# One matmul a head instead of two half-width ones in the diagonal term of a state-space layer

## The chip, the cores and the metric

The kernel runs on one NeuronCore of a Trainium2 chip. The metric is the device time of one execution in microseconds (us), as the median of several runs.

## The reference

The reference is one layer of a sequence model on 32 sequences of 512 tokens with 256 channels: a Mamba-2-like mixer and a mixture-of-experts feed-forward part, each with a layer norm before and behind it and a residual. What matters here is the mixer's state-space sum, which is computed in float32. Per head h it is

```python
Lmat = jnp.exp(segsum(Adt))                                   # decay from token s to token l, 0 above the diagonal
Y_diag = jnp.einsum('bcln,bcsn,bhcls,bcshp->bclhp', Cr, Br, Lmat, xdt)   # inside a chunk
Y_off  = jnp.einsum('bcln,bchpn,bhcl->bclhp', Cr, states_prev, jnp.exp(Acs))  # from the state before it
```

With 8 heads of 64 channels. The reference takes chunks of 64 tokens; the sum doesn't depend on the chunk's length, and the kernel takes 128.

## The kernel before, in words

The 32 sequences are pipelined: one loop iteration does the mixer of one sequence, the feed-forward part of the sequence before it, and the entry (norm, query projection, rotary embedding) of the next one. Around 30 such steady iterations lie a lead, a `first` iteration without feed-forward part, a `tail` without entry, and a `drain` with the feed-forward part alone. In each block the order of the instructions on every engine is written out by hand; TensorE (PE) runs the lists `first()`, `iteration()`, `tail()` and `drain()`. PSUM banks go round in three rings: three banks "a" (tiles `apb`) for the mixer, two "f" (`fpb`) for the feed-forward part, one "p" (`ppb`) for the entry, and two accumulators `acc`.

Of the mixer, each iteration does for each of the four 128-token chunks c, on these engines:

- SyncE's queue broadcasts rows of cumulated decays into `seg[:, c % 2]` (128 tokens x 8 heads x 128 tokens); GpSimd (POOL) masks them, ScalarE (ACT) takes the exponential, VectorE (DVE) multiplies by `CBs`, the product of C and B (L1167). That gives the stationary operands of `diagonal(c)`.
- `diagonal(c)` on PE (the matmul is L1577) multiplies, head by head, the 128 x 128 block of `seg` with the 64 columns of `xdt` that belong to the head, and writes 64 columns of one bank, `yd`.
- DVE adds `yd` and the part from the state (L1191, L1193), POOL adds and gates (L622, L623), PE transposes (`y_by_channel`), and `project_out` follows.

Most other matmuls of PE are "split": float32 values are held as a rounded high and a low part (type float32r), and `split_mm` (L1443) makes three matmuls of each product. `diagonal`, `CB` (L1547), `cumulate` (L1518 to L1520), `state` (L1567) and `from_state` (L1560) take float32 as it is; the program runs each float32 matmul as two pairs of a weight load (LDWEIGHTS) and a MATMUL, so that the 16 matmuls of one `diagonal(c)` are 32 pairs in the trace. `logits` (L1492, L1494) multiplies 128-column stationary blocks with moving operands only 32 and 16 columns wide. `down(j)` (L1631) is the feed-forward part's second projection; `down(10)` waits for POOL's split of the hidden values (`hidL`, L652).

Of the kernel before, what the change touches and what calls it, by code (L numbers as in the profile page):

```python
# [12 lines left out]
P = 128  # L13
# [19 lines left out]
def build(nc, x, wq_t, wzx_t, conv_w, conv_b, dt_bias, a_log, d_param, npw, ngw, wo_t,  # L33
# [6 lines left out]
    with ctx:  # L40
        def sb(name, shape, dt=fp32):
            return ctx.enter_context(nc.sbuf_tensor(name, shape, dt))
# [44 lines left out]
        xdt = sb("xdt", [P, 2, DI])  # L87
        xdec = sb("xdec", [P, 2, DI])
        xD, ysp = sb("xD", [P, 2, DI]), sb("ysp", [P, DI])
        seg = sb("seg", [P, 2, HS, P])  # L90
# [1316 lines left out]
        def _(pe):  # L1407
# [9 lines left out]
            def slot(name):  # L1417

                part, n = way.plan.where[name]
                w = len(BANKS[part])  # L1420
                if n >= w:
                    s, k = out_of(way.plan.slots[part][n - w][0], way.plan)
                    pe.wait_ge(sem[s], now(s, k) if SEM[s][3] else k)
                elif part != "p":
                    old = way.before if part in way.before.slots else way.plan
                    s, k = out_of([slot[0] for slot in old.slots[part][n::w]][-1], old)
                    pe.wait_ge(sem[s], k)
                return way.bank(name)

            def read_out(name):  # L1430
                s, k = out_of(name, way.plan)
                pe.wait_ge(sem[s], now(s, k) if SEM[s][3] else k)

            def fill(name, ins):
                part, n = way.plan.where[name]
                ins.then_inc(sem[f"{part}_for_{way.plan.slots[part][n][1]}"], 1)
# [132 lines left out]
            def diagonal(c):  # L1569
                b = slot(f"yd{c}")  # L1570
                read_out(f"xt{c}")
                pe.wait_ge(sem["m_ready"], c + 1)
                for h in range(HS):
                    hs = slice(h * PD, (h + 1) * PD)
                    for n in range(2):
                        ls = slice(n * P // 2, (n + 1) * P // 2)
                        ins = nc.tensor.matmul(b[ls, hs], seg[:, c % 2, h, ls], xdt[:, c % 2, hs], start=True, stop=True)  # L1577
                fill(f"yd{c}", ins)

            def y_by_channel(c):  # L1580
# [80 lines left out]
            def first():  # L1661
                begin("first", "pa")
                consts(); weights_split(1, 2); project_z(0, 0); project_z(0, 1); project_z(1, 0)
                project_z(2, 0); project_z(1, 1); project_z(3, 0); project_x(4); project_x(5); project_x(0)
                project_z(2, 1); project_x(1); cumulate(); project_x(2); settled("ad_ready"); project_x(3)
                project_z(3, 1); x_by_token(0); CB(); x_by_token(1); B_by_token(); state(0); diagonal(0)
                state(1); from_state(1); diagonal(1); x_by_token(2); from_state(2); state(2); x_by_channel(0)
                y_by_channel(0); diagonal(2); x_by_token(3); weights_split(3); project_out(0)
                settled("a_out_ACT", "xdec_ready"); y_by_channel(1); project_q(0); project_out(1)
                from_state(3); y_by_channel(2); x_by_channel(1); diagonal(3); project_q(1); settled("xn_ready")  # L1670
                settled("m_ready"); project_out(2); settled("p_out_DVE"); y_by_channel(3); h_by_channel(0)
                project_out(3); settled("p_out_ACT"); settled("a_out_DVE", "yg_ready"); h_by_channel(1)
                settled("qn_ready")
                weights_split(*range(4, len(SPLIT)))
                assert not open_
# [117 lines left out]
```

## Time and profile before

| | |
|---|---|
| median of 3 runs | 3134.47 us (3129.83 to 3137.47) |
| the profiled execution's own time | 3137.47 us |
| its span, first to last instruction | 3135.8 us |
| busy in the span | PE 98%, PE weight load 84%, DVE 75%, POOL 65%, ACT 62% |
| granted PE clock, mean | 0.99 |

Durations in the profile are those of single instructions from issue to end. PE's matmuls overlap, so that the distance from one start to the next says more of what an instruction costs than its duration does.

### The profile page before, as it was taken

What the parts mean: (1) busy time and instruction counts of PE and PEld (TensorE: products, weight loads), DVE (VectorE), ACT (ScalarE), POOL (GpSimd) and SP (SyncE); (2) the same over time, 40 slices, a digit from 0 to 9 for tenths busy, and PEclk for the clock granted to TensorE, in tenths of its full rate; (3) what the DMA queues carried; (4) which work ended last, traced back from release to release, by engine and by line L of the source; (5) the groups of instructions that cost most, each with busy time, mean ns of one, the idle gap of its engine ahead of it and who ended that gap; (6) DMA issues with size and microseconds to landing.
All of it is one profiled execution on the core that took longest, in us unless ns stands there. A gap on an engine that the chain in (4) does not pass through costs nothing.

```text
span 3135.8 us, 66479 instructions
## 1 busy us (share of the span) xinstructions
PE 3058.7 (98%) x21696; PEld 2624.5 (84%) x21696; DVE 2360.5 (75%) x5104; ACT 1934.2 (62%) x4149; POOL 2041.9 (65%) x2311
## 2 busy tenths in 40 slices
PE   5799999999999999999999999999999999999997
PEld 4688888888888888888888888888888888888876
DVE  5877877777777777777777777777777778777762
ACT  5566666666666566666666666666666666656562
POOL 2477666677666677666677666776666776666774
PEclk8899999999999999999999999999999999999998
DMA  3123222222222222222222222222222122222221
GB/s 125 41 69 89 74 76 66 67 67 88 74 65 69 70 72 81 78 68 61 73 78 78 81 67 58 67 87 78 78 66 62 67 88 74 81 61 67 68 82 41
DMA packets 143435, 227.37 MB, mean 73 GB/s; under 512 B 18976, under 2 KB 88352, under 8 KB 143392
## 3 DMA queue, kind: packets, MB, share of 16 engines
q1 hardware_dynamic: 126496, 210.06, 20.4%
q0 software_dynamic: 16896, 16.78, 4.1%
q8 instruction: 22, 0.36, 0.0%
q14 instruction: 21, 0.17, 0.0%
HBM read 174.87 MB, written 35.13 MB: 67 GB/s over the span
## 4 chain that ended last, share of the span: by engine, by line
PE 68%; POOL 24%; issue 2%; DMA 1%; DVE 1%; ACT 0%; POOLq 0%; SPq 0%; DVEq 0%; ACTq 0%
PE fpb L1443 25%; PE apb L1443 16%; PE acc L1631 13%; POOL hidL L652 5%; POOL hid L647 5%; POOL xD L622 3%; PE apb L1452 3%; PE apb L1577 2%; POOL zs L623 2%; PE apb L1567 2%; POOL rstd L583 1%; PE apb L1560 1%; PE ppb L1443 1%; POOL qrot L596 1%; POOL seg L607 1%
## 5 line engine op out<-in xcount | busy, mean ns | idle before, releaser
L652 POOL TENSOR_TENSOR hidL<-hid,hidH 128x512 fp32r<-128x512 f32 x384 | 546.2, 1422 | 239.3 <-ACT hidH L914 231.5
L1130 DVE SCALAR_TENSOR_TENSOR xc<-apb,cw,xc 128x511 f32<-128x511 f32 (+2 forms) x576 | 427.9, 747 | 70.3 <-ACT xc L827 42.1
L1631 PE MATMUL acc<-WDH,hidH 128*128 128x256 f32 x1536 | 458.2, 298 | 5.5 <-POOLq L654 4.7
L914 ACT CAST hidH<-hid 128x512 fp32r<-128x512 f32 x384 | 236.5, 616 | 368.2 <-POOL hid L647 310.2
L1631 PE MATMUL acc<-WDH,hidL 128*128 128x256 f32 x1536 | 432.3, 281 | 0.0
L1631 PE MATMUL acc<-WDL,hidH 128*128 128x256 f32 x1536 | 431.6, 281 | 0.0
L647 POOL TENSOR_TENSOR hid<-hid,cb 128x512 f32<-128x512 f32 x256 | 348.2, 1360 | 38.0 <-DMA cb<-c_row 13.4
L1249 DVE TENSOR_TENSOR hid<-hid,fpb 128x512 f32<-128x512 f32 x384 | 261.1, 680 | 142.4 <-PE fpb L1443 138.9
L1443 PE MATMUL fpb<-fTh,UH 128*128 128x512 f32 x768 | 336.4, 438 | 0.0
L1443 PE MATMUL fpb<-fTh,GH 128*128 128x512 f32 x768 | 319.5, 416 | 0.0
L845 ACT ACTIVATE seg<-seg,acs 128x128 f32<-128x128 f32 x1024 | 313.6, 389 | 8.9 <-ACT cb L895 5.7
L1631 PEld LDWEIGHTS acc<-WDH,hidH 128*128 128x128 f32 x1536 | 290.3, 189 | 26.7 <-POOLq L654 10.8
L1443 PE MATMUL fpb<-fTh,GL 128*128 128x512 f32 x768 | 304.8, 397 | 0.0
L1443 PE MATMUL fpb<-fTh,UL 128*128 128x512 f32 x768 | 303.8, 396 | 0.0
L1443 PE MATMUL fpb<-fTl,GH 128*128 128x512 f32 x768 | 303.7, 395 | 0.0
L1443 PE MATMUL fpb<-fTl,UH 128*128 128x512 f32 x768 | 302.5, 394 | 0.0
L1631 PEld LDWEIGHTS acc<-WDL,hidH 128*128 128x128 f32 x1536 | 290.8, 189 | 12.8 <-issue 7.2
L903 ACT ACTIVATE hid<-fpb 128x512 f32<-128x512 f32 x384 | 228.9, 596 | 115.5 <-PE fpb L1443 75.4
L1631 PEld LDWEIGHTS acc<-WDH,hidL 128*128 128x128 f32 x1536 | 290.2, 189 | 0.0
L622 POOL TENSOR_TENSOR xD<-xD,xdt 128x512 f32<-128x512 f32 x128 | 209.4, 1636 | 23.5 <-DVEq L1196 23.4
L827 ACT ACTIVATE xc<-apb,cbv,cw 128x512 f32<-128x512 f32 x192 | 149.2, 777 | 112.2 <-PE apb L1443 68.4
L1167 DVE TENSOR_TENSOR seg<-seg,CBs 128x1024 f32<-128x1024 f32 x128 | 166.0, 1297 | 43.1 <-ACT seg L845 33.6
(195 smaller groups left out, 8604.4 us busy)
## 6 DMA issues: line engine op xcount, KB each, us to landing
seg<-acs_row SPq DMA_DIRECT2D x128, 512.0 KB, 4.2
cb<-c_row SPq DMA_DIRECT2D x512, 128.0 KB, 2.9
xsP<-in_x SPq DMA_DIRECT2D x32, 512.0 KB, 3.7
xc<-qrot SPq DMA_DIRECT2D x32, 512.0 KB, 3.4
xc<-in_x SPq DMA_DIRECT2D x32, 512.0 KB, 4.4
out<-xc SPq DMA_DIRECT2D x32, 512.0 KB, 2.9
out<-xn POOLq DMA_DIRECT2D x32, 512.0 KB, 6.0
ZL_loaded<-in_wzx_t SPq DMA_DIRECT2D x2, 512.0 KB, 4.5
```

The lines of the kernel that those rows point to most:

```text
L622: own.do(G.tensor_tensor(xD[:, c % 2, :], xD[:, c % 2, :], xdt[:, c % 2, :], ALU.add))
L647: G.tensor_tensor(hid[:, j % 2, :], hid[:, j % 2, :], cb[:, r % 2, :], ALU.mult).then_inc(sem["routed_ready"], 1)
L652: own.do(G.tensor_tensor(hidL[:, j % 2, :], hid[:, j % 2, :], hidH[:, j % 2, :].bitcast(fp32), ALU.subtract))
L827: A.activation(xc[:, b, :], way.bank(f"xc{b}")[:], ACT.Identity, bias=cbv[:, b:b + 1], scale=cw[:, b, TAPS - 1:TAPS]).then_inc(sem["conv_f ...
L845: ins = A.activation(seg[:, c % 2, h, :], seg[:, c % 2, h, :], ACT.Exp, bias=acs[:, 0, c * HS + h:c * HS + h + 1])
L903: own.do(A.activation(hid[:, j % 2, :], way.bank(f"G{j}")[:], ACT.Silu))
L914: A.copy(hidH[:, j % 2, :], hid[:, j % 2, :]).then_inc(sem["hidden_high"], 1)
L1130: ins = V.scalar_tensor_tensor(xc[:, b, s:], src[:, 0:T - s], cw[:, b, TAPS - 1 - s:TAPS - s], xc[:, b, s:], ALU.mult, ALU.add)
L1167: V.tensor_tensor(seg[:, c % 2, :, :], seg[:, c % 2, :, :], CBs[:, c, :].unsqueeze(1).broadcast_to([P, HS, P]), ALU.mult).then_inc(sem["m_ ...
L1249: own.do(V.tensor_tensor(hid[:, j % 2, :], hid[:, j % 2, :], way.bank(f"U{j}")[:], ALU.mult))
L1443: ins = nc.tensor.matmul(dst, l, r, start=n == 0, stop=n == total - 1)
L1631: ins = nc.tensor.matmul(dst, l[:, w, tk], r[:, j, :], start=j == 0 and t % 2 == 0 and n == 0, stop=j == HB - 1 and n == 2, skip_group_che ...
```

## The change

`diagonal(c)` made two matmuls for each head: the stationary operand's first 64 columns into the output's partitions 0 to 63, and its other 64 columns into the partitions 64 to 127, both against the same moving operand. Now one matmul takes all 128 columns. The values are the same; one `diagonal(c)` has 8 matmuls instead of 16. Nothing else is changed.

```diff
                 pe.wait_ge(sem["m_ready"], c + 1)
                 for h in range(HS):
                     hs = slice(h * PD, (h + 1) * PD)
-                    for n in range(2):
-                        ls = slice(n * P // 2, (n + 1) * P // 2)
-                        ins = nc.tensor.matmul(b[ls, hs], seg[:, c % 2, h, ls], xdt[:, c % 2, hs], start=True, stop=True)
+                    ins = nc.tensor.matmul(b[:, hs], seg[:, c % 2, h, :], xdt[:, c % 2, hs], start=True, stop=True)
                 fill(f"yd{c}", ins)
```

## Rows read from the trace of the kernel before

**Rows 1.** The page: busy time by engine, share of the span, instructions.

```profile
PE 3058.7 (98%) x21696; PEld 2624.5 (84%) x21696; DVE 2360.5 (75%) x5104; ACT 1934.2 (62%) x4149; POOL 2041.9 (65%) x2311
```

**Rows 2.** Busy time by stretch: length, five engines (instructions), clock, DMA share, GB/s.

```profile
62.94:152.80 89.86, 68.82 (x442) 53.78 (x442) 74.07 (x139) 48.66 (x108) 40.80 (x48) 0.86 0.12 42
...
152.80:2984.10 2831.30, 2828.99 (x20290) 2435.37 (x20289) 2183.55 (x4752) 1786.03 (x3857) 1906.36 (x2158) 1.00 0.24 72
...
2984.10:3135.80 151.70, 129.40 (x835) 109.74 (x833) 70.48 (x154) 66.47 (x130) 85.87 (x88) 0.91 0.25 64
```

**Rows 3.** Instructions grouped by line and shape: count, busy us, mean ns, idle before.

```profile
L1577 PE MATMUL apb<-xdt,seg 128*64 128x64 f32 x4096 | 148.0, 225 | 2.4 <-DVE seg L1167 2.4
...
L1577 PEld LDWEIGHTS apb<-xdt,seg 128*64 128x64 f32 x4096 | 130.4, 138 | 38.4 <-issue 34.3
...
L1547 PEld LDWEIGHTS apb<-xc 128*128 128x128 f32 x256 | 34.3, 195 | 2.7
```

**Rows 4.** PE's timeline around one `diagonal(0)` of the loop: start us, length us.

```profile
1583.18 0.28 PE L1443 MATMUL apb<-ZL,hTh 128*128 128x256 f32 x1
1583.30 0.28 PE L1443 MATMUL apb<-ZH,hTl 128*128 128x256 f32 x1
1583.51 1.15 PE L1577 MATMUL apb<-xdt,seg 128*64 128x64 f32 x32
1584.59 0.50 PE L1443 MATMUL fpb<-fTh,UH 128*128 128x512 f32 x1
1584.93 0.39 PE L1443 MATMUL fpb<-fTl,UH 128*128 128x512 f32 x1
1585.16 0.40 PE L1443 MATMUL fpb<-fTh,UL 128*128 128x512 f32 x1
```

**Rows 5.** PE's timeline around the `CB` of the tail.

```profile
2983.85 0.40 PE L1443 MATMUL fpb<-fTh,UL 128*128 128x512 f32 x1
2984.09 1.05 PE L1547 MATMUL apb<-xc 128*128 128x128 f32 x8
2984.89 0.48 PE L1443 MATMUL fpb<-fTh,GH 128*128 128x512 f32 x1
2985.21 0.39 PE L1443 MATMUL fpb<-fTl,GH 128*128 128x512 f32 x1
```

**Rows 6.** PE's timeline of one `logits` of the loop (16 matmuls) and one `cumulate`.

```profile
1548.47 0.18 PE L1492 MATMUL fpb<-R,fTh 128*128 128x32 f32 x1
...
1550.17 0.37 PE L1443 MATMUL apb<-ZH,hTh 128*128 128x264 f32 x1
...
1561.47 0.30 PE L1518 MATMUL apb<-ad,upper 128*128 128x32 f32 x2
1561.61 0.39 PE L1519 MATMUL apb<-ad,ones 128*128 128x32 f32 x2
1561.92 0.41 PE L1520 MATMUL apb<-upper,ad 128*32 128x128 f32 x2
```

**Rows 7.** The chain that ended last, one iteration: start us, length us, where.

```profile
1488.73 1.11 PE apb L1577 x32
...
1490.90 1.29 POOL xD L622
...
1541.93 1.26 POOL hidL L652
1543.28 1.68 PE acc L1631 x12
```

**Rows 8.** PE's timeline at the start of `down(10)` in two iterations running.

```profile
1448.18 0.60 PE L1462 MATMUL fpb<-ident,xdt 128*128 128x128 f32 x4
1448.54 0.36 PE L1631 MATMUL acc<-WDH,hidH 128*128 128x256 f32 x1
...
1542.62 0.60 PE L1462 MATMUL fpb<-ident,xdt 128*128 128x128 f32 x4
1543.28 0.39 PE L1631 MATMUL acc<-WDH,hidH 128*128 128x256 f32 x1
```

## The prediction

> **What bounds the kernel now.** I read the page's busy times first: PE is busy for 98% of the span, the next engine, VectorE, for 75% [rows 1]. A mean can hide stages with other limits, so the second view is busy time by stretch. The 30 steady iterations last 2831.30 us, 94.4 each, and PE is idle there for 2.3 us in all, at a granted clock of 1.00, the upper of its two levels (2.4 GHz). The `first` iteration is another thing: PE is busy for 68.8 of 89.9 us, VectorE for 74.1. From the tail's `CB` to the end it is 129 of 152 us [rows 2]. So in the loop, which holds 120 of the 128 calls of `diagonal`, PE is the limit.
>
> "Busy" is modelled, and overlapping matmuls cover short waits. The third view is therefore the chain that ended last. In some iterations it leaves PE at the end of `diagonal(0)`, runs through POOL for 52 us, and comes back to PE at `down(10)` [rows 7]. What that means I read from PE's own timeline there: in one iteration `down(10)` starts 0.36 us behind the transposes before it, in the next one 0.66 [rows 8]. So POOL makes PE wait 0.30 us in one iteration and not at all in the other. POOL is close behind PE on that stretch, and no more than that.
>
> **The change, part by part.** What it removes: 8 of 16 matmuls in each `diagonal(c)`, that is 16 of 32 pairs of weight load and matmul, 2048 of 4096 in the whole program [rows 3]. What it adds: nothing in number; the 16 pairs that are left have a stationary operand of 128 columns instead of 64. The moving operand stays at 64 columns. No semaphore, no DMA and no other engine's instruction is touched, and the order stays.
>
> *Price before.* From the start of the first pair to the start of what follows, a `diagonal` takes 1584.59 - 1583.51 = 1.08 us for 32 pairs, 0.034 a pair. It has an edge on either side. The matmul ahead starts 0.21 us before it, where one of 256 columns takes 0.12 (1583.30 - 1583.18), so 0.09 goes in. Behind it, the first 512-column matmul takes 0.34 until the next one starts, where the second takes 0.23 (1585.16 - 1584.93), so 0.11 goes out [rows 4]. Together 1.08 + 0.09 + 0.11 = 1.28 us.
>
> *Price after.* The trace holds no float32 matmul with 128 stationary and 64 moving columns, so I go to its neighbours. `CB` has the same stationary size and 128 moving columns, twice what the new form has: 8 pairs in 2984.89 - 2984.09 = 0.80 us. The matmul before it takes its ordinary 0.24, and the one behind 0.32, which is 0.09 too long. Together 0.89 us for 8, 0.111 each [rows 5]. `CB` alone can't tell whether the loading of 128 columns or the streaming of 128 sets this pace. The other neighbours can: in `logits`, with 32 and 16 moving columns in turn, 16 matmuls take 1550.17 - 1548.47 = 1.70 us, 0.106 each (of which one short first step makes the mean smaller), and in `cumulate`, float32 with 32 moving columns, four pairs take 1561.92 - 1561.47 = 0.45 us, 0.112 each [rows 6]. From 16 to 128 moving columns the pace is the same, so it is the load of 128 stationary columns that sets it, and 64 moving columns lie between. I take 0.111, so 16 x 0.111 = 1.78 us. The bounds are 0.106 from `logits`, 1.70 us, and 0.111 with the 0.20 of edges kept, 1.98 us.
>
> The weight loads' own durations say why the halves are cheap today. One of 64 columns lasts 138 ns, one of 128 lasts 195 [rows 3], so 64 columns more cost 57 ns. One after the other, 32 loads at 57 would take 1.8 us; the 32 pairs took 1.08. The two halves, which go to different halves of the output's partitions, are loaded side by side.
>
> The Trainium skill ("TensorE: Matmul & The Clock Gate", section on LDWEIGHTS) puts a load at columns / 1.2 ns, which is 53 and 107 ns. By this alone 32 halves cost 1.71 us and 16 wholes 1.71, and the change would move nothing. The trace agrees with the difference between the two sizes (57 ns) and not with the sum, since 1.08 us was measured. "TensorEngine Tiling (Array Packing)", under key properties, has the missing half: tiles of the array can load and multiply in parallel, and a change of the tiling mode drains the engine. The edges of 0.09 and 0.11 us are of that kind, though `CB`, which isn't tiled, shows 0.09 on its far side as well.
>
> *The difference:* 1.78 - 1.28 = 0.50 us for each `diagonal`, with bounds of 1.70 - 1.28 = 0.42 and 1.98 - 1.28 = 0.70. In the loop 120 x 0.50 = 60 us. I take this for all four positions in the iteration, though their neighbours differ.
>
> *What is absorbed.* Three of the four calls, `diagonal(1)` to `diagonal(3)`, lie between the end of `diagonal(0)` and `down(10)`, in the stretch where POOL's 52 us run beside PE. PE grows there by 3 x 0.50 = 1.5 us and POOL doesn't, so the 0.30 us wait goes, in every second iteration: 15 x 0.30 = 4.5 us less. A wait elsewhere can't grow from this: every consumer of `yd` gets it 0.50 us later, and PE's place at which it needs the result moves by the same 0.50. VectorE and POOL are only less busy per iteration.
>
> *Ends.* `first` has four calls at a granted clock of 0.86 on average, with PE idle for a quarter of the time [rows 2], and the tail's last two lie beside the same POOL work. For the eight together I take 2 us, between 0 (all hidden) and 6 (nothing hidden, and half-speed loads in `first`).
>
> *The sum:* 60 - 4.5 + 2 = 57.5 us on the profiled execution's 3137.47 us, 3195. That execution is the slowest of the three runs, 3.0 us above their median of 3134.47; the difference belongs to the run and not to the kernel, so I set 57.5 us on the median: **3192 us**.
>
> **The rivals.**
>
> *Fewer matmuls win.* If the 128-column load were hidden as well as the halves' are, a pair would cost what the moving operand costs. Today two halves stream the same 64 columns in 1.08 / 16 = 0.068 us. Then a `diagonal` takes 16 x 0.068 = 1.08 us and has no edges: 0.20 us less, 128 times, 26 us less, 3109 us. The sign turns at 1.28 / 16 = 0.080 us for each pair. For it speaks that PE's weight loads are busy for 84%, not all of the time, and the halving of the count. Against it, none of the 128-column runs with narrow moving operands goes below 0.106. The Trainium skill ("TensorEngine Tiling (Array Packing)", "Instruction Overhead") says that a matmul with a free dimension of 1 takes as long as one of 60, by an overhead of some 60 cycles; by that rule too the count would decide. The trace's 0.034 us for a pair of half width speaks for so small a cost per instruction, and `logits` shows that this isn't the limit with 128 columns.
>
> *POOL sets the pace.* If the iteration were really POOL's chain from `diagonal(0)` to `down(10)` plus PE's part from there to `diagonal(0)`, then only `diagonal(0)` would count: 30 x 0.50 = 15 us, with the ends 3150 us. For it speaks the chain [rows 7]; against it, PE's idle time of 2.3 us in the loop and the 0.30 us that PE waits at `down(10)` [rows 2, 8], which 1.5 us of new PE work exceed.
>
> *More than the load.* The edges stay although the array isn't tiled any more (128 x 0.20 = 26 us more), or the granted clock falls because the array now has longer stretches with little streaming: 3218 us for the first. For it speaks the 0.09 behind `CB`, which I have counted in already; against it the clock of 1.00 in the whole loop, which has `CB`, `logits` and transposes at the same pace [rows 2, 5, 6].
>
> *No change*, 3134 us. The price of a pair would have to be 0.080 us, for which no row speaks, or the halves' loads would have to run one after the other, 32 in some 1.8 us as now 16 wholes; against that stand the 1.08 us [rows 4].
>
> **How the numbers follow.** The forecast has 0.84, fewer matmuls win 0.06, POOL sets the pace 0.03, more than the load 0.05, no change 0.02. With 0.106 for the pair and nothing at the ends the time is 3134.5 + 120 x 0.42 - 4.5 = 3180; with nothing absorbed, the ends at 6 and a third of the edges kept (9 us), it is 3134.5 + 60 + 6 + 9 = 3210. The runs of the kernel before spread by 8 us, so I take the low end 4 us lower: the range is 3176 to 3210 us. It leaves out the rivals, 0.16, and little of the forecast. A difference of under 0.3% (9 us) can't be told from none here. Slower by more than that: 0.84 + 0.03 + 0.05 = 0.92. Faster 0.06, the same 0.02.
>
> **What would show each step right or wrong.** In the changed profile, L1577 should have 2048 pairs of form 128*128, with weight loads of 190 to 195 ns instead of 138. A `diagonal` of the loop should take 1.7 us from its start to the next line's, with no gap of 0.09 ahead of it. A loop iteration should last 94.4 + 4 x 0.50 - 0.15 = 96.2 us, at a granted clock of 1.00. The 0.66 us at `down(10)` should be 0.36 in every iteration, and the chain through POOL should be gone from the loop. If a `diagonal` takes 1.1 us, the load was hidden, and the kernel is faster. If it takes 1.7 us and the iteration grows by 0.5 only, POOL was the limit. Edges that stay at 0.2 show the third rival.

## The result and the profile after

| | before | after |
|---|---|---|
| median | 3135.73 us (3129.83 to 3137.47, 4 runs) | 3184.68 us (3184.29 to 3194.02, 4 runs) |
| ratio | | 1.0164, 95% interval 1.0147 to 1.0180 |
| span of the profiled execution | 3135.8 us | 3185.9 us |

The changed kernel is 49 us slower, with half the matmuls in `diagonal`. It was forecast at 3192 us, with 3176 to 3210 as the range.

The first view is busy time by stretch. These windows run from the first instruction of the first steady iteration's `CB` to that of the tail's, and answer to the last two of [rows 2]; the third is one iteration, from `CB` to `CB`.

```profile
154.26:3038.10 2883.84, 2882.40 (x18369) 2528.48 (x18368) 2217.88 (x4752) 1787.04 (x3857) 1896.46 (x2158) 1.00 0.24 71
3038.10:3185.90 147.80, 125.91 (x772) 108.09 (x770) 70.04 (x155) 66.55 (x130) 85.56 (x88) 0.97 0.25 65
...
1311.05:1407.45 96.40, 96.36 (x616) 84.52 (x615) 74.15 (x160) 59.78 (x129) 63.33 (x73) 1.00 0.24 72
```

The loop grew from 2831.30 to 2883.84 us, by 52.5; the end behind it shrank from 151.70 to 147.80. PE is still idle for only 1.4 us in the loop, at the same granted clock of 1.00.

The second is PE's timeline around one `diagonal(0)`, for [rows 4]:

```profile
1610.93 0.28 PE L1443 MATMUL apb<-ZH,hTl 128*128 128x256 f32 x1
1611.04 1.89 PE L1575 MATMUL apb<-xdt,seg 128*128 128x64 f32 x16
1612.74 0.48 PE L1443 MATMUL fpb<-fTh,UH 128*128 128x512 f32 x1
1613.06 0.39 PE L1443 MATMUL fpb<-fTl,UH 128*128 128x512 f32 x1
```

From start to start it is 1.70 us instead of 1.08. The gap of 0.09 us ahead of it is gone: the matmul before it starts 0.11 us earlier, as one of its size usually does. Behind it 0.32 - 0.23 = 0.09 are left: 1.79 us in all, against 1.28. The weight loads, in the listing by line, now last what `CB`'s last [rows 3]:

```profile
L1575 PEld LDWEIGHTS apb<-xdt,seg 128*128 128x128 f32 x2048 | 246.7, 194 | 11.9 <-issue 6.6
L1575 PE MATMUL apb<-xdt,seg 128*128 128x64 f32 x2048 | 246.1, 274 | 2.9 <-DVE seg L1167 2.8
```

The third is the page's chain that ended last. Before, POOL held 24% of it; now:

```profile
PE 95%; DVE 0%; POOL 0%; ACT 0%; issue 0%; ACTq 0%; DVEq 0%; POOLq 0%
```

And `down(10)` starts 0.35 us behind its transposes, as in the first of the two iterations of [rows 8]:

```profile
1667.04 0.60 PE L1462 MATMUL fpb<-ident,xdt 128*128 128x128 f32 x4
1667.39 0.36 PE L1629 MATMUL acc<-WDH,hidH 128*128 128x256 f32 x1
```

### The profile page after: what moved, and what is told of

The parts are those of the page before. It is cut to its first block, busy times and chain, and to the rows that moved or that the text cites. A ratio compares the mean times of both kernels' runs of the same rounds, so it can differ in the third digit from the quotient of the medians.

```text
span 3185.9 us, 62383 instructions
## 1 busy us (share of the span) xinstructions
PE 3112.3 (98%) x19648; PEld 2722.1 (85%) x19648; DVE 2394.2 (75%) x5104; ACT 1935.2 (61%) x4149; POOL 2031.2 (64%) x2311
## 4 chain that ended last, share of the span: by engine, by line
PE 95%; DVE 0%; POOL 0%; ACT 0%; issue 0%; ACTq 0%; DVEq 0%; POOLq 0%
PE fpb L1443 34%; PE apb L1443 20%; PE acc L1629 17%; PE apb L1575 7%; PE apb L1452 4%; PE ppb L1443 3%; PE apb L1560 3%; PE apb L1567 2%; PE ppb L1462 2%; PE apb L1547 1%; PE fpb L1492 1%; PE fpb L1462 1%; PE fpb L1494 1%; PE fpb L1608 0%; PE apb L1520 0%; PE apb L1519 0%
## 5 line engine op out<-in xcount | busy, mean ns | idle before, releaser
L1575 PEld LDWEIGHTS apb<-xdt,seg 128*128 128x128 f32 x2048 | 246.7, 194 | 11.9 <-issue 6.6
L1575 PE MATMUL apb<-xdt,seg 128*128 128x64 f32 x2048 | 246.1, 274 | 2.9 <-DVE seg L1167 2.8
L1167 DVE TENSOR_TENSOR seg<-seg,CBs 128x1024 f32<-128x1024 f32 x128 | 198.4, 1550 | 43.6 <-ACT seg L845 34.1
```

Source lines behind the costliest of these rows:

```text
L1167: V.tensor_tensor(seg[:, c % 2, :, :], seg[:, c % 2, :, :], CBs[:, c, :].unsqueeze(1).broadcast_to([P, HS, P]), ALU.mult).then_inc(sem["m_ ...
L1575: ins = nc.tensor.matmul(b[:, hs], seg[:, c % 2, h, :], xdt[:, c % 2, hs], start=True, stop=True)
```

## The experiments

Two questions stood open behind the result: whether it is the load of 128 columns that costs (and the halves that save by loading side by side), and where the 7.5 us between 60 and 52.5 in the loop went. The iteration's length below is the mean of 29 in the profile, `CB` to `CB`. The thirtieth stretch, up to the tail's `CB`, is some 8 us shorter in every kernel (86.4 us before), which is why 2831.30 / 30 gave 94.4 us and not 94.65.

| kernel | iteration, us | median, us | ratio to before (95%) |
|---|---|---|---|
| before | 94.65 | 3135.73 | |
| before, profiled again | 94.45 | 3132.07, one run | |
| changed | 96.40 | 3184.68 | 1.0164 (1.0147 to 1.0180) |
| narrow_moving | 96.42 | 3190.57, one run | |
| halves_apart | 97.44 | 3220.67 | 1.0246 (1.0228 to 1.0263) |
| only_first | 94.96 | 3145.17 | 1.0056 (1.0040 to 1.0071) |
| all_but_first | 95.89 | 3173.44 | 1.0148 (1.0132 to 1.0163) |
| cumulate_halves | 94.82 | 3130.17 | 1.0005 (0.9996 to 1.0015) |
| quarters_once | 94.43 | 3126.83 | 0.9997 (0.9988 to 1.0006) |
| quarters_twice | 94.75 | 3136.49, one run | |
| quarters_thrice | 94.30 | 3125.34 | 0.9985 (0.9976 to 0.9994) |
| quarters | 100.19 | 3297.53 | 1.0494 (1.0476 to 1.0511) |
| whole_four_times | 123.49 | 4049.53, one run | |

The kernel before had medians of 3127 to 3142 us beside these runs, so that ratios and iterations are to be compared, not times across rows.

### Load or stream: narrow_moving

```diff
-                    hs = slice(h * PD, (h + 1) * PD)
+                    hs = slice(h * PD, h * PD + PD // 2)
                     ins = nc.tensor.matmul(b[:, hs], seg[:, c % 2, h, :], xdt[:, c % 2, hs], start=True, stop=True)
```

> The changed kernel with a moving operand of 32 columns a head instead of 64; the other 32 output columns of each head are left out. If the load of 128 stationary columns sets the pace of 0.111 us a pair, nothing moves: a diagonal of the loop takes 1.70 to 1.73 us from its start to the next line's, the iteration 96.4 us, the run 3184 us within its 10 us of spread. If streaming the moving columns sets it or has a share in it, the pace falls with them, towards half of 0.111: a diagonal takes 0.9 to 1.3 us, the iteration 93 to 95 us, the run 3080 to 3140 us.

PE's timeline around `diagonal(0)`:

```profile
1611.49 1.87 PE L1575 MATMUL apb<-xdt,seg 128*128 128x32 f32 x16
1613.20 0.49 PE L1443 MATMUL fpb<-fTh,UH 128*128 128x512 f32 x1
```

1.71 us with half the moving columns, 1.70 with all of them. Streaming the moving columns has no share in the pace; 0.11 us is what a load of 128 columns costs.

### Side by side: halves_apart

```diff
-                for h in range(HS):
-                    hs = slice(h * PD, (h + 1) * PD)
-                    for n in range(2):
-                        ls = slice(n * P // 2, (n + 1) * P // 2)
+                for n in range(2):
+                    ls = slice(n * P // 2, (n + 1) * P // 2)
+                    for h in range(HS):
+                        hs = slice(h * PD, (h + 1) * PD)
                         ins = nc.tensor.matmul(b[ls, hs], seg[:, c % 2, h, ls], xdt[:, c % 2, hs], start=True, stop=True)
```

> The kernel before with its two loops exchanged: first the eight matmuls into partitions 0 to 63, then the eight into 64 to 127. The same 32 pairs of the same shapes, but neighbours now share a half. If halves are cheap because two neighbouring loads go into different halves side by side, they now stand in line at 53 to 57 ns: 32 x 0.055 = 1.76 us and 0.20 us of edges, 0.68 us more for each diagonal than before, the iteration 94.45 + 2.7 = 97.2 us, the run 3136 + 128 x 0.68 - 5 = 3218 us, slower than the changed kernel. If a half-width pair simply costs 0.034 us wherever it goes (cost by count and width alone), nothing moves: 1.08 us, 94.7 us, 3136 us.

```profile
1625.14 0.28 PE L1443 MATMUL apb<-ZH,hTl 128*128 128x256 f32 x1
1625.35 1.90 PE L1577 MATMUL apb<-xdt,seg 128*64 128x64 f32 x32
1627.18 0.49 PE L1443 MATMUL fpb<-fTh,UH 128*128 128x512 f32 x1
```

The same 32 pairs of the same shapes take 1627.18 - 1625.35 = 1.83 us instead of 1.08, 0.057 each, only because neighbours share a half. The single starts in the trace say the same: well inside a call, one pair starts every 0.058 us here, and two pairs start every 0.058 us in the kernel before. So the halves' whole gain is lost, and the call is slower than the changed kernel's, which pays 1.70 and no edge ahead. The iteration came out at 97.44 us where 97.2 was expected: the sum had 0.055 us for a pair.

### Where the wait went: only_first, all_but_first, before_again

```diff
+                whole = c == 0        # only_first; all_but_first has c > 0
                 for h in range(HS):
                     hs = slice(h * PD, (h + 1) * PD)
-                    for n in range(2):
-                        ls = slice(n * P // 2, (n + 1) * P // 2)
+                    for n in range(1 if whole else 2):
+                        ls = slice(0, P) if whole else slice(n * P // 2, (n + 1) * P // 2)
```

> The change in diagonal(0) alone; the other three calls keep their halves. This is the one call that lies ahead of POOL's chain to down(10). PE as the limit: 0.50 us more in each iteration, and the 0.30 us wait at down(10) stays in every second one, because nothing between diagonal(0) and down(10) has grown: iteration 94.66 + 0.50 = 95.2 us, still of two alternating lengths, the run 15 us longer. POOL as the limit: the same 0.50 us here, so this run tells the two apart only together with the next one.

> The change in diagonal(1) to diagonal(3) alone, the three calls that lie beside POOL's chain. PE as the limit: 3 x 0.50 = 1.5 us more, less the wait at down(10) of 0.2 us on average: iteration 94.66 + 1.3 = 95.95 us and of one length, the run 39 us longer. POOL as the limit: nothing, 94.7 us, 0 us longer.

> The kernel before, unchanged, profiled once more. The question is whether the 0.30 us wait at down(10) belongs to the kernel. If it does, about every second iteration has it again (94.85 and 94.45 us). If it hangs on how POOL's and the other engines' instructions happen to fall in an execution, its share differs, and with it the mean length of an iteration, anywhere from 94.4 to 94.85 us.

The iterations are 94.96 and 95.89 us, and the runs 18 and 46 us longer than those of the kernel before beside them, where 15 and 39 were expected. POOL as the limit is out: `all_but_first` costs more than a microsecond an iteration. The account of the wait is out too. `only_first` should have kept it in every second iteration, and it has it in none:

```profile
1449.25 0.60 PE L1462 MATMUL fpb<-ident,xdt 128*128 128x128 f32 x4
1449.60 0.36 PE L1632 MATMUL acc<-WDH,hidH 128*128 128x256 f32 x1
```

Nor has the unchanged kernel, when it is profiled again:

```profile
1445.92 0.60 PE L1462 MATMUL fpb<-ident,xdt 128*128 128x128 f32 x4
1446.27 0.36 PE L1631 MATMUL acc<-WDH,hidH 128*128 128x256 f32 x1
```

Its 29 iterations all last 94.45 us. Counted from there the steps add up: `only_first` 0.51, `all_but_first` 1.44, the changed kernel 1.95, which is 0.51 + 1.44. So in the kernel before the wait comes and goes with the execution. `cumulate_halves` and `quarters_twice`, below, have it in nearly every iteration, in one profiled execution each; `quarters_once` has it in two iterations at most and `quarters_thrice` in none. What decides it is not shown.

The wait also costs more than the 0.30 us at the start of `down(10)`. In the first profile, the first `hTh,ZH` matmul with 512 columns behind `down(10)` starts 1450.82 - 1448.18 = 2.64 us after the transposes in an iteration without the wait, and 1545.66 - 1542.62 = 3.04 us after them in one with it ([rows 8] has the transposes):

```profile
1450.82 0.39 PE L1443 MATMUL apb<-hTh,ZH 128*128 128x512 f32 x1
...
1545.66 0.39 PE L1443 MATMUL apb<-hTh,ZH 128*128 128x512 f32 x1
```

That is 0.40 us, the whole difference between the two lengths of 94.45 and 94.85 us; 15 of the 29 iterations have the longer one.

### The same means elsewhere: cumulate_halves

```diff
-                nc.tensor.matmul(b[:, 0:n], upper[:], rhs, start=True, stop=True)
-                nc.tensor.matmul(b[:, n:2 * n], ones[:], rhs, start=True, stop=True)
+                for dst, lhs in ((slice(0, n), upper), (slice(n, 2 * n), ones)):
+                    for m in range(2):
+                        ms = slice(m * P // 2, (m + 1) * P // 2)
+                        nc.tensor.matmul(b[ms, dst], lhs[:, ms], rhs, start=True, stop=True)
```

> The kernel before, with the same means put to use where they aren't yet: the first two matmuls of cumulate (128 stationary, 32 moving columns, four pairs) are made in halves, eight pairs. If wide loads set the pace there (0.112 us a pair, 0.45 us for four) and halves load side by side (0.058 us for two pairs), 0.22 us of each iteration go; the edge ahead of the third matmul, which is narrow already, only moves to the front: iteration 94.45 us and no less where POOL makes PE wait at down(10), so 0.1 to 0.2 us less, the run 3 to 7 us shorter (0.1 to 0.2%). If the edge comes on top (0.1 us) and POOL's wait takes the rest, nothing can be measured.

PE's timeline around it:

```profile
1559.50 0.28 PE L1443 MATMUL apb<-ZH,hTl 128*128 128x256 f32 x1
1559.71 0.31 PE L1521 MATMUL apb<-ad,upper 128*64 128x32 f32 x4
1559.85 0.29 PE L1521 MATMUL apb<-ad,ones 128*64 128x32 f32 x4
1560.06 0.41 PE L1522 MATMUL apb<-upper,ad 128*32 128x128 f32 x2
```

The eight pairs take 1560.06 - 1559.71 = 0.35 us, where four took 0.45 [rows 6]. That is less of a gain than the expected 0.22, because the change from halves to the 32-column matmul behind them has an edge too. And the matmul ahead takes 0.21 us instead of its usual 0.12, the other edge. From its start to L1522 it is 0.56 us, and before it was 0.45 + 0.12 = 0.57. This execution had the wait at `down(10)` as well. Nothing can be measured: 1.0005, with 1 inside the interval.

### Quarters

```diff
-                    for n in range(2):
-                        ls = slice(n * P // 2, (n + 1) * P // 2)
+                    parts = 4        # quarters; 4 if c == 0, c < 2, c < 3 and else 2: once, twice, thrice
+                    for n in range(parts):
+                        ls = slice(n * P // parts, (n + 1) * P // parts)
```

> The kernel before with four matmuls of 32 stationary columns a head, into four quarters of the partitions, 64 pairs for each diagonal. Three theories. (a) Side by side in four, with the 64 moving columns as the next limit (half of CB's 128 at 0.111 us, so 0.056 us for each set of four): a diagonal stays at 1.0 to 1.1 us, the run at 3136 us. (b) The loads alone set the pace, 0.028 us for a quarter: 16 x 0.030 = 0.5 us, 0.6 us less each, the run 3136 - 77 = 3060 us. (c) A pair has a cost of its own near 0.03 us that the halves already pay: 64 x 0.034 = 2.2 us, 1.1 us more each, the run 3136 + 140 = 3276 us. I hold (a) for the likeliest, (c) next.

The time, 3297.53 us, is near what was written for a cost of each pair (3276). The trace shows another cause. PE's timeline around `diagonal(0)`, and then the loop's head in the same iteration:

```profile
1362.91 1.10 PE L1577 MATMUL apb<-xdt,seg 128*32 128x64 f32 x64
1363.94 0.51 PE L1443 MATMUL fpb<-fTh,UH 128*128 128x512 f32 x1
...
1414.70 0.36 PE L1443 MATMUL apb<-ZH,hTh 128*128 128x264 f32 x1 [1.46 <-PEq L1530]
1414.90 0.28 PE L1443 MATMUL apb<-ZL,hTh 128*128 128x264 f32 x1
1417.48 0.38 PE L1443 MATMUL apb<-ZH,hTl 128*128 128x264 f32 x1 [2.30 <-issue]
1417.66 0.42 PE L1443 MATMUL apb<-ZH,hTh 128*128 128x264 f32 x1
1417.88 0.42 PE L1443 MATMUL apb<-ZL,hTh 128*128 128x264 f32 x1
```

64 pairs take 1.03 us, 0.05 less than 32 halves: expectation (a). A quarter's load has half the columns of a half's (110 ns long against 138, which is 28 ns for 32 columns where 64 more columns cost 57), and yet the time hardly falls, so something else is the next limit. The streaming of the 64 moving columns fits, by float32 matmuls of the kernel before that have 512:

```profile
1586.10 1.02 PE L1560 MATMUL apb<-S,xc 128*128 128x512 f32 x2
1586.95 1.02 PE L1567 MATMUL apb<-xdec,Btok 128*128 128x512 f32 x2
```

Two of them take 0.85 us, so 64 columns would take 0.85 / 2 / 8 = 0.053 us, an estimate. Well inside the call, four quarters start every 0.057 us. The halves' 0.058 lies as near to it, so that they leave quarters little to gain. No run takes moving columns away from halves or quarters, so this stays an estimate.

But at the first instructions of the loop's body PE now stands still, 1.46 and 2.30 us in this iteration, and behind the stop matmuls come every 0.22 us instead of 0.12; the granted clock there, from 1417.90 to 1419.90, is 0.50, the lower level (1.2 GHz):

```profile
1417.90:1419.90 2.00, 2.00 (x11) 2.00 (x11) 0.19 (x2) 0.00 (x0) 0.84 (x1) 0.50 0.03 8
```

Ahead of its fall PE had stood still twice in 5 us. The instruction queue on the profile's page points at what PE waits for; the kernel before had 22 packets there:

```profile
q8 instruction: 278, 4.55, 0.6%
```

Three of these packets fall into the 10 us around the stop shown, from 1410 to 1420:

```profile
q8 instruction: 3, 0.05, 1.9%
```

In the kernel before, this queue moves nothing at all between 310 and 2960 us, which is nearly the whole loop.

Three more kernels went after the body's size, and a fourth after the quarters themselves: in `whole_four_times` each full-width matmul is made four times, which gives the same 64 pairs a call.

```diff
-                    ins = nc.tensor.matmul(b[:, hs], seg[:, c % 2, h, :], xdt[:, c % 2, hs], start=True, stop=True)
+                    for _ in range(4):
+                        ins = nc.tensor.matmul(b[:, hs], seg[:, c % 2, h, :], xdt[:, c % 2, hs], start=True, stop=True)
```

> Quarters in diagonal(0) alone, 710 pairs of load and matmul in PE's loop body; with quarters in all four calls it had 806, PE stood still at the loop's head for some 5 us in each iteration and the instruction queue had 278 packets instead of 22. If the loop body's size is what costs there, from some size on, this one either fits (iteration 94.4 to 94.7 us, instruction packets near 22, the run as before within 3 us) or shows the same stop at the loop's head. If quarters themselves cost it, a fourth part of 5.5 us comes, 1.4 us in each iteration, the run 40 us longer.

> Quarters in diagonal(0) and diagonal(1): 742 pairs of load and matmul in PE's loop body, between 710 (no stop) and 806 (some 5 us in each iteration). If the size of the body decides at some limit, this one is either wholly on the good side (iteration 94.3 to 94.4 us, some 22 instruction packets) or on the bad one (over 99 us, over 200 packets). If each quarter above a few costs, the iteration is in between, near 96 us.

> Quarters in diagonal(0) to diagonal(2): 774 pairs in PE's loop body. By a limit on the body's size: on the same side as 742 or on the bad one, with nothing between. By a cost for each quarter: 98 us an iteration.

> The changed kernel with every matmul of diagonal made four times over, which leaves the result as it is: 64 pairs for each diagonal, 806 in PE's loop body as with quarters in all four calls, but all of full width. Without a stop at the loop's head the iteration is 96.4 + 4 x 48 x 0.111 = 117.7 us and the instruction queue has some 20 to 25 packets. If the size of the body is what made PE stand still, there are over 200 packets here too and the iteration is 3 to 6 us longer than 117.7. If it came from the quarters, there is no stop.

Once, twice and thrice (710, 742 and 774 pairs in the body) had iterations of 94.43, 94.75 and 94.30 us and no stop; twice had the wait at `down(10)` throughout. `whole_four_times`, with 806 full-width pairs, had 123.5 us where 117.7 was expected without a stop. Both kernels with the stop have it at the head of every pass of the body but the first, behind the branch back: the first of the 29 iterations lasts 94.24 us in `quarters` and 117.83 in `whole_four_times`, the 28 behind it 100.40 and 123.69 on average. The instruction queue of `quarters_thrice`, and then that of `whole_four_times`:

```profile
q8 instruction: 25, 0.41, 0.1%
```

```profile
q8 instruction: 278, 4.55, 0.5%
```

So in this program it is the body's size: 774 pairs fit, 806 don't, whether they are quarters or of full width. A body of 806 pairs has 1612 loads and matmuls and 59 semaphore, counter and branch instructions. The 256 packets above the 22 are about nine in each iteration of the loop, of 16 KB each. The Trainium skill ("Runtime: NRT & Kernel Launch", "Instruction fetch mechanics") says that PE's instruction memory is 128 KiB, 2048 instructions, filled in blocks of 16 KiB, and that a taken branch to a target outside the current window of two pages forces a fetch before execution goes on. The trace agrees in the packets' size and in the place of the stop, at the target of the loop's branch; the limit that the runs show lies between 1607 and 1671 instructions, below the 2048.

> The same kernel as quarters_thrice, timed against the kernel before. Its iteration was 94.30 us where the kernel before has 94.45 without and 94.85 with the wait at down(10): 0.15 us less in each of 30, so 3 to 5 us, a ratio of 0.9985 to 0.9990, if the wait comes equally often to both. A ratio within 0.0005 of 1 means that the wait's coming and going is larger than the gain.

`quarters_thrice` was timed against the kernel before in five rounds (the run named quarters_thrice_timed): 3125.34 us against 3130.24, ratio 0.9985, interval 0.9976 to 0.9994. It is the one version that beats both the kernel before and the changed one, the former by 5 us. The shorter calls explain 30 x 0.15 = 4.5 of them; as both of its profiled executions are without the wait at `down(10)`, a part may also be the wait's absence.

## Why the prediction was right, point by point

*PE is the limit in the loop:* right. The iteration took up the whole of `diagonal`'s growth, 1.95 us for four calls against the executions without the wait.

*Price before, 1.28 us, and after, 1.78:* right, 1.28 and 1.79. That the pace comes from the load was argued from `logits` and `cumulate`, and narrow_moving shows it. The 0.112 us a pair that `cumulate` seemed to give was partly luck: its first two pairs take 0.14 us and its second two 0.31 [rows 6], a short step and an edge that happen to make up for each other. That halves are cheap because they load side by side was argued from durations, and halves_apart shows it. The edge ahead went, as the sum had it.

*60 us in the loop:* with their edges the four calls grew by 0.51, 0.50, 0.50 and 0.51 us, 2.02 in all; the iteration by 1.95, 58.5 us for 30. The remaining 0.07 are steps of some 10 ns in matmuls between the calls, whose reason is not shown. The prediction's length of an iteration, 96.2 us, was too short against 96.40, because it started from 94.4, which has the short thirtieth stretch in it.

*The wait absorbed, 4.5 us:* the reason was wrong, and that the amount came near was luck. The failing step is "three of the four calls lie in the stretch where POOL's 52 us run beside PE, so the wait goes". The wait went in `only_first` too, where nothing in this stretch grew, and it was absent in the kernel before when profiled again. Against the first profile the loop grew 6 us less than the work explains (52.5 instead of 58.5), because that execution happened to have the wait in 15 iterations, and there it cost 0.40 us and not 0.30. The chain through POOL in [rows 7] looked like 52 us of POOL's own work. That POOL was close behind PE is right, but no more: in the changed kernel PE grew by 1.5 us on this stretch and 95% of the chain lies on PE.

*The ends, +2 us:* mis-sized; measured -2.4. The start came 0.9 us later before any `diagonal` ran, the `first` iteration took 90.4 us instead of 89.9, and the part behind the loop was 3.9 us shorter, at a mean granted clock of 0.97 instead of 0.91 [rows 2]. What the ends take differs from one execution to another by more than eight calls could add: the `first` iteration took 87.0 us in `all_but_first`, where three of its four calls are changed, and 90.2 in the kernel before, profiled again.

*The sum:* 57.5 us forecast, 49 measured: 3 us by the loop, 4.4 by the ends, the rest by the runs' spread.

*The rivals:* "fewer matmuls win" fell with the 0.11 us pace; its fixed cost per instruction fell with the quarters too, where 64 pairs took 1.03 us, 0.016 a pair. The Trainium skill ("TensorEngine Tiling (Array Packing)", "Instruction Overhead") has an overhead of some 60 cycles for each matmul, by which a pair would take at least 0.025 us at 2.4 GHz, an estimate; the trace doesn't agree, and the measurement decides. "POOL sets the pace" fell with all_but_first. "More than the load" fell with the edge ahead, which went, and with the granted clock, which stayed at 1.00 in the loop.

## What to carry to other kernels

When a float32 matmul has few moving columns (here 64 or fewer, against 128 stationary ones), its price is the load of its stationary operand, and two matmuls of half the width into the two halves of the output's partitions, taken in turn, cost less than one of full width: 0.068 us against 0.11. They must alternate, and each block of them pays some 0.1 us at either edge, so that four full-width pairs (`cumulate`) gain nothing by it. The gain is shown for float32 and 64 moving columns alone. Before adding instructions to a loop's body, look at its size: a stop at the loop's head with hundreds of packets on the instruction queue means that it no longer fits, and the total time alone would have blamed the wrong thing.

## What wasn't expected of the hardware

PE's loop body had a limit between 1607 and 1671 instructions (in this program), above which each iteration behind the first fetched some nine blocks of 16 KB and lost some 6 us (94.24 to 100.40), part of it at the lower clock. And the same kernel ran its loop at 94.45 us an iteration in one execution and at 94.45 and 94.85 by turns in another, a difference of 6 us in the whole run that no change of the kernel made.
